# A linear-attention and mixture-of-experts layer: the inter-chunk product as a ninth term of the sum over d, and the clamp as a minimum on the reciprocal

## The diff under test

ACT copies `inter_ps` into a ninth column of `prod`, whose rows become nine long, so that the sum over d holds the inter-chunk part; the sum is written to PSUM (`num_ps`, beside `inter_ps`). The addition and the clamp on DVE go. The reciprocal reads the sum, and one instruction takes the minimum of the reciprocal and 1/DEN_MIN and multiplies. On PE, `inter` now stands ahead of `state` and `turn_o`; on ACT, the new copy stands between `copy_qT` and `copy_oT`. The sum over d waits for that copy.

```diff
@@ -121,9 +121,7 @@
         qk = sb("qk", [P, GROUP, 2 * D])
         v1 = sb("v1", [P, 2 * GROUP, H * HE])
         kv = sb("kv", [P, GROUP, KV])
-        prod = sb("prod", [P, KV])
-        num = sb("num", [P, H * HE])
-        den = sb("den", [P, H])
+        prod = sb("prod", [P, H * HE, HD + 1])
         rden = sb("rden", [P, H])
         o = sb("o", [P, 2, D])
         qT = sb("qT", [P, 2, P])
@@ -193,7 +191,7 @@
         pre_ps = B[2:5]
         state_ps = B[5][:, 0:H * HE]
         qT_ps = B[1][:, 0:P]
-        inter_ps = B[6][:, 0:H * HE]
+        inter_ps, num_ps = B[6][:, 0:H * HE], B[6][:, H * HE:2 * H * HE]
         y_ps, oT_ps = B[7][:, 0:D + E], B[7][:, 256:256 + P]
         fold_ps = B[7][:, 0:D + E]
         rank_ps = [B[7 if g == GROUPS - 1 else 0][:, 3 * D:3 * D + (GROUP + 1) * E] for g in range(GROUPS)]
@@ -223,13 +221,12 @@
         state_used = sem("state_used")
         inter_done = sem("inter_done")
         state_done = sem("state_done")
-        inter_used = sem("inter_used")
+        inter_added = sem("inter_added")
         o_done = sem("o_done")
         oTp_done = sem("oTp_done")
         oT_done = sem("oT_done")
         y_done = sem("y_done")
         summed = sem("summed")
-        den_done = sem("den_done")
         rden_done = sem("rden_done")
         y_used = sem("y_used")
 
@@ -572,6 +569,7 @@
             def inter(g, m):
                 n = GROUP * g + m
                 pe.wait_ge(qT_done, n + 1)
+                pe.wait_ge(state_used, n + 1)
                 after(pe, o_done, n)
                 pe.matmul(inter_ps, qT[:, m % 2, :], state_m[:, m % 2, :], start=True, stop=True)\
                   .then_inc(inter_done, 1)
@@ -647,8 +645,8 @@
                         project(g, m + 3)
                         fold_router()
                     if m == 1:
+                        inter(0, 0)
                         state(0, 0)
-                        inter(0, 0)
                         project(g, m + 3)
                         fold_output()
                     return
@@ -665,11 +663,11 @@
                         prefix(g, m - 1)
                 if isinstance(g, int) and g == 0 and m == 2:
                     pe.wait_ge(fold_used, 2)
+                if exists(g, m - 1):
+                    inter(g, m - 1)
+                    state(g, m - 1)
                 if exists(g, m - 2):
                     turn_o(g, m - 2)
-                if exists(g, m - 1):
-                    state(g, m - 1)
-                    inter(g, m - 1)
                 if route == 1:
                     ranks(g - 1)
                 if exists(g, m - 2):
@@ -775,6 +773,13 @@
                 ac.wait_ge(qTp_done, n + 1)
                 after(ac, inter_done, n - 1)
                 ac.copy(qT[:, m % 2, :], qT_ps).then_inc(qT_done, 1)
+
+            def add_inter(g, m):
+
+                n = GROUP * g + m
+                ac.wait_ge(inter_done, n + 1)
+                after(ac, summed, n)
+                ac.copy(prod[:, :, HD], inter_ps).then_inc(inter_added, 1)
 
             def copy_oT(g, m):
                 n = GROUP * g + m
@@ -859,6 +864,8 @@
                     keep_output()
                 if exists(g, m - 1) and not (g == 0 and m == 1):
                     copy_qT(g, m - 1)
+                if exists(g, m - 1):
+                    add_inter(g, m - 1)
                 if exists(g, m - 2):
                     copy_oT(g, m - 2)
                 if route == 1:
@@ -958,35 +965,30 @@
                     nh = h1 - h0
                     cols = nh * HE * HD
                     ve.tensor_tensor(
-                        prod[:, h0 * HE * HD:h1 * HE * HD].rearrange("p (h e d) -> p h e d", e=HE, d=HD),
+                        prod[:, h0 * HE:h1 * HE, 0:HD].rearrange("p (h e) d -> p h e d", e=HE),
                         pre_ps[b][:, 0:cols].rearrange("p (h e d) -> p h e d", e=HE, d=HD),
                         q[:, h0:h1, :].unsqueeze(2).to_broadcast([P, nh, HE, HD]), ALU.mult).then_inc(pre_used, 1)
                     between(b)
                 ve.wait_ge(pre_used, 3 * (n + 1))
-                after(ve, inter_used, n)
-                ve.tensor_reduce(num[:, :], prod[:, :].rearrange("p (c d) -> p c d", d=HD), AX.X,
-                                 ALU.add).then_inc(summed, 1)
+                ve.wait_ge(inter_added, n + 1)
+                after(ve, o_done, n)
+                ve.tensor_reduce(num_ps, prod[:, :, :], AX.X, ALU.add).then_inc(summed, 1)
                 between(3)
                 if n == 0:
                     features(g, m + 3)
                 if exists(g, m + 1):
                     mask_state(g, m + 1)
                 between(4)
-                ve.wait_ge(inter_done, n + 1)
+                between(5)
                 ve.wait_ge(summed, n + 1)
-                after(ve, o_done, n)
-                ve.tensor_tensor(inter_ps, inter_ps, num[:, :], ALU.add).then_inc(inter_used, 1)
-                between(5)
-                ve.wait_ge(inter_used, n + 1)
-                ve.tensor_scalar(den[:, :], heads(inter_ps)[:, :, HD], DEN_MIN, None, ALU.max).then_inc(den_done, 1)
+                ve.reciprocal(rden[:, :], heads(num_ps)[:, :, HD]).then_inc(rden_done, 1)
                 between(6)
-                ve.wait_ge(den_done, n + 1)
-                ve.reciprocal(rden[:, :], den[:, :]).then_inc(rden_done, 1)
                 between(7)
                 ve.wait_ge(rden_done, n + 1)
                 after(ve, oTp_done, n - 1)
-                ve.tensor_tensor(o[:, m % 2, :].rearrange("p (h d) -> p h d", d=HD), heads(inter_ps)[:, :, 0:HD],
-                                 rden[:, :].unsqueeze(2).to_broadcast([P, H, HD]), ALU.mult).then_inc(o_done, 1)
+                ve.scalar_tensor_tensor(out=o[:, m % 2, :].rearrange("p (h d) -> p h d", d=HD),
+                                        in0=rden[:, :].unsqueeze(2).to_broadcast([P, H, HD]), scalar=1.0 / DEN_MIN,
+                                        in1=heads(num_ps)[:, :, 0:HD], op0=ALU.min, op1=ALU.mult).then_inc(o_done, 1)
                 between(8)
 
             def by_token(t):
```

## What the kernel has to compute

```python
q = jax.nn.elu(x @ Wq.T) + 1.0            # 16 heads of 8
k = jax.nn.elu(x @ Wk.T) + 1.0
kv = jnp.einsum('blhd,blhe->blhde', k, v)
kv_cumsum = jnp.cumsum(kv, axis=1)
k_cumsum = jnp.cumsum(k, axis=1)
out = jnp.einsum('blhd,blhde->blhe', q, kv_cumsum)
normalizer = jnp.clip(jnp.einsum('blhd,blhd->blh', q, k_cumsum), 1e-06, None)
out = out / normalizer[..., None]
x = _layernorm(x + out @ Wo.T)
x = _layernorm(x + _L0_ffn_ref(x, ...))   # top 2 of 8 experts, gelu(gate0) * gate1
```

## Where the time went without the edit

| what | value |
|---|---|
| measured runs | 194.93, 195.1, 193.3 us (median 194.93) |
| the profiled execution | 193.94 us, its span 192.1 us |
| PE busy | 159.5 us (83% of the span) |
| DVE busy | 139.3 us (73%) |
| POOL busy | 133.1 us (69%) |
| ACT busy | 85.2 us (44%) |
| the product with q, line 960, 48 instructions | 23.8 us busy, mean 546 ns |
| the sum over d, line 967, 16 instructions | 21.6 us busy, mean 1353 ns |
| DVE busy from 24 to 84 us, in steps of 10 us | 9.72, 9.69, 9.79, 9.65, 9.79, 9.81 of 10 us |
| PE busy in the same steps | 9.73, 5.47, 9.39, 8.59, 9.28, 6.80 of 10 us |

### Its profile

One profiled execution on the slowest core, in us unless ns is written; L12 is line 12 of the kernel. 1 busy time (PEld: TensorE's weight loads), 2 busy tenths in 40 slices (PEclk: granted clock), 3 DMA queues, 4 the chain that ended last, 5 costly groups with the idle time before them and its releaser, 6 DMA issues.

```text
span 192.1 us, 3439 instructions
## 1 busy us (share of the span) xinstructions
PE 159.5 (83%) x824; PEld 118.7 (62%) x824; DVE 139.3 (73%) x486; ACT 85.2 (44%) x302; POOL 133.1 (69%) x119
## 2 busy tenths in 40 slices
PE   7998999829899789459585999979999999799900
PEld 5865665507565556336363876757888888589700
DVE  0289999999999999999767587554666666404760
ACT  2434676505453524127133355444666666400470
POOL 7587559987789888870775777777656665631760
PEclk9999999996999789995869699999999999999995
DMA  4896000000010000011610125465444111109541
GB/s 130 225 409 265 0 7 0 0 0 0 0 31 29 28 29 29 28 42 39 146 42 28 42 79 145 130 178 139 114 114 125 56 41 44 55 27 284 185 140 52
DMA packets 16659, 16.60 MB, mean 86 GB/s; under 512 B 2704, under 2 KB 14480, under 8 KB 16512
## 3 DMA queue, kind: packets, MB, share of 16 engines
q1 hardware_dynamic: 14336, 11.68, 20.7%
q0 software_dynamic: 2304, 4.69, 7.3%
HBM read 9.64 MB, written 6.73 MB: 85 GB/s over the span
## 4 chain that ended last, share of the span: by engine, by line
PE 32%; DVE 28%; issue 13%; DMA 7%; SPq 7%; POOL 6%; ACT 4%; DVEq 0%; POOLq 0%; ACTq 0%
DVE prod L960 8%; PE bank L718 7%; DVE num L967 4%; PE bank L704 4%; PE bank L547 3%; PE bank L706 3%; PE bank L705 3%; PE bank L726 3%; PE bank L562 3%; POOL zbuf L467 3%; DMA pl<-both 3%; DMA zin<-zbuf 2%; PE bank L695 2%; SPq L390 2%; PE bank L631 2%
## 5 line engine op out<-in xcount | busy, mean ns | idle before, releaser
L511 POOL DMA_INDIRECT both<-yout,zin x39 | 37.5, 961 | 17.0 <-DVE yout L1214 13.3
L448 POOL TENSOR_TENSOR kv<-v,qk 128x1152 f32<-128x1152 f32 x16 | 34.9, 2181 | 10.1 <-DVE qk L932 7.7
L467 POOL DMA_INDIRECT zbuf<-rows,slot x32 | 31.6, 988 | 14.4 <-issue 7.8
L562 PE MATMUL bank<-kv,C 128*128 128x432 f32 (+1 forms) x96 | 38.2, 539 | 0.0
L562 PEld LDWEIGHTS bank<-kv,C 128*128 128x128 f32 x96 | 19.2, 214 | 15.0 <-issue 14.3
L718 PEld LDWEIGHTS bank<-w_l,actT 128*128 128x128 f32 x156 | 21.0, 194 | 9.1 <-issue 8.9
L718 PE MATMUL bank<-w_l,actT 128*128 x156 | 25.3, 286 | 1.1 <-ACT actT L891 1.1
L1214 DVE COPY yout<-bank 128x128 f32<-128x128 f32 x39 | 11.3, 290 | 19.2 <-PE bank L718 19.1
L960 DVE TENSOR_TENSOR prod<-bank,qk 128x432 f32<-128x432 f32 (+1 forms) x48 | 23.8, 546 | 0.8 <-PE bank L562 0.8
L967 DVE TENSOR_REDUCE num<-prod 128x144 f32<-128x1152 f32 x16 | 21.6, 1353 | 0.5
L886 ACT ACTIVATE gelu<-bank 128x256 f32<-128x256 f32 x39 | 15.0, 384 | 15.6 <-PE bank L706 15.6
(11 more groups left out here) (130 smaller groups left out, 321.5 us busy)
## 6 DMA issues: line engine op xcount, KB each, us to landing
zin<-zbuf SPq DMA_DIRECT2D x39, 65.0 KB, 2.1
w_g<-in_gate_w SPq DMA_DIRECT2D x4, 512.0 KB, 7.3
pl<-both SPq DMA_DIRECT2D x8, 256.0 KB, 5.1
w_l<-in_lin_w SPq DMA_DIRECT2D x1, 1024.0 KB, 10.0
out<-pl SPq DMA_DIRECT2D x8, 128.0 KB, 1.8
both<-yout,zin POOLq DMA_INDIRECT x39, 2.4
zbuf<-pads SPq DMA_DIRECT2D x8, 65.0 KB
xTs<-in_xT SPq DMA_DIRECT2D x1, 512.0 KB, 6.0
```

What stands on the lines that cost most here:

```text
L448: pool.tensor_tensor(kv[:, s, :].rearrange("p (h e d) -> p h e d", e=HE, d=HD), a, b, ALU.mult).then_inc(kv_done, 1)
L467: pool.indirect_dma_start(zbuf, bass.IndirectOffsetOnAxis(ap=slot[:, g, r, j:j + 1].bitcast(U32), axis=0), rows[:, GROUP * g + j, r, :], N ...
L511: pool.indirect_dma_start(both, bass.IndirectOffsetOnAxis(ap=zin[:, b, D + 1:D + 2].bitcast(U32), axis=0), yout[:, b, :], None).then_inc(p ...
L562: pe.matmul(pre_ps[b][:, 0:c1 - c0], const("tri"), kv[:, s, c0:c1], start=True, stop=True)\
```

## A guess before measuring

DVE was taken to limit the 16 chunks, busy 9.6 of every 10 us from 24 to 84 us. Seven chunks at 0.4 us gave 2.8 us, less about 0.6 us: 194.9 to 192.7 us, range 190.4 to 195.0.

## Timing with the edit

The change made the kernel slower. Medians of 20 runs each: 194.28 us before, 196.81 us after. The forecast was 192.7 us, with a range of 190.4 to 195.0.

A forecast was written before the change was run, and what follows sets the result against it.

The forecast's parts named there:

- seven chunks: Chunks 0 to 2, 7, 8, 11 and 15, the only ones expected to gain: 0.4 us each, 2.8 us together.
- the price of the new chain at the ends: Last chunk, perhaps the first: inter on PE, ACT's copy and the sum end after the product, taking back about 0.6 us.
- The strongest way to the other side: Most chunks: ACT delivers the ninth column late, the sum waits some 0.5 us each, about 198 us; slower by over 1%: 0.12.
- The gain per chunk: DVE, chunks without routing: addition and clamp go, 0.54 us, less about 0.15 us for the longer sum; net 0.4 us.
- The sum grew: DVE's sum over d: nine columns instead of eight make its 1.35 us about 0.15 us longer.
- Strided writes of the product: DVE's product with q: it keeps its size, and its stride of nine was put at no cost.
- Chunks in which POOL splits weights: Chunks 3 to 6: POOL sets the pace, features take 1.03 instead of 0.41 us, a shorter DVE only waits longer.
- what DVE saves mostly reaches the end: After the last chunk: the experts follow when it is through, so DVE's saving should mostly reach the end; about 2.2 us net.

## Review

### Why the prediction was wrong

The prediction said: DVE limits the chunks; a plain chunk (one without routing) gets 0.4 us shorter, seven chunks 2.8 us; the new chain over PE and ACT takes back 0.6 us at the ends; the time falls by 2.2 us to 192.7. The kernel instead went from 194.28 to 196.81 us.

**The main cause is one wait in the first chunk.** DVE's first sum over d waited 2.87 us for ACT's copy into the ninth column. PE's product of q with the state of the earlier chunks (inter) was ready at about 13.2 us, but in ACT's fixed order the copy stood behind the activations of a later chunk's inputs, which wait for a projection on PE, and behind the copy of the output weights; it ran at 15.54 us. Nothing in the chunks took this up: the kernel was 2.7 us behind at the first sum (16.11 against 13.39 us) and 3.0 us behind when DVE, at the end of chunk 14, worked out the slot numbers, the places to which POOL scatters the tokens for the experts (93.46 against 90.42), and the profiled span is 3.2 us longer. In between, a second wait of 1.90 us in chunk 7 and the gains of the plain chunks nearly made each other up. With only that first copy moved ahead in ACT's order the kernel took 194.37 us, 2.4 us less in the medians; against the kernel before of the same batch the ratio fell from 1.0083 [1.0047, 1.0119] to 1.0044 [1.001, 1.0079], intervals that overlap. The kernel before, with only such a wait added to its first sum (2.18 us), became slower by 1.2%, interval 0.6 to 1.8% (194.87 against 193.41 us).

**The step that failed** was the price of the new chain at the ends. The prediction looked at it for the last chunk "and perhaps in the first" and put 0.6 us on both, from the length of inter and of the copy (0.3 us estimated, 0.42 measured). In the last chunk it cost nothing: the sum started when the product with q was done. In the first it cost 2.87 us, because the prediction did not follow ACT's order there. The rows to see it were those of the trace before: ACT copied the output weights at 15.30 us, and the first sum started at 13.39 us. The strongest way to the other side named the right mechanism (the ninth column delivered late by ACT's order) with the wrong extent: "some 0.5 us in each" of most chunks and 198 us, where it was 2.87 us once. The other long wait, 1.90 us in chunk 7, came from the chain on PE at a low clock.

**The gain per chunk was right.** From sum to reciprocal a plain chunk took 1.64 us instead of 2.03 us. The sum grew by 0.16 us for the 0.15 forecast. Strided writes of the product cost nothing, 547 against 546 ns. Chunks in which POOL splits weights gained nothing, as said: there the features ended only with POOL's instruction (1.13 us instead of the free 0.42).

**A second step failed: that what DVE saves mostly reaches the end.** With the first copy moved ahead the last division came 2.6 us earlier than in the kernel before, about the gain forecast, and yet the kernel took 194.37 us against 193.98, ratio 1.0044. In its trace those slot numbers came only 1.1 us earlier, and these lie on the chain that ended last: POOL's six scatters follow them, then its last roots for the layer norm, which started at once at 97.08 us, where before POOL had waited 0.48 us for the last chunk (98.68). So of the last chunk's 1.5 us no more than that 0.48 us counts. Two routing chunks lost time besides: a routing step that reads two tiles of SBUF took 0.50 instead of 0.18 us, and the first step of the table that assigns rows to the experts' tiles 1.11 instead of 0.66 us, both while POOL made an outer product, since DVE now arrived there earlier. The Trainium skill, "SBUF — State Buffer", section "SBUF: two separate sides", says that DVE with two SBUF inputs and GpSimd share a port pair that one holds for a whole instruction; these rows agree, and the division, which has one input in PSUM, took its 0.28 to 0.29 us while POOL split weights too.

Behind the slot numbers the experts' stage differs from execution to execution by more than the change is worth. From there to the end of the span it took 101.7 us before, 101.8 us after and 101.9 us with the first copy ahead, but 99.3 us in the kernel before with the wait added and 104.3 us in the version with idle products on PE in the middle of the chunks, all with the same experts' stage. Why is open.

**A tie that the prediction did not see:** the product shares a bank with the sum, so it may only be written once the chunk before is divided, and it then stands ahead of PE's way to the next prefix sums. Before, it waited for the same division, but DVE's sum did not wait for it. In the profiled run of the change PE's granted clock was 0.57 of full speed from 44 to 52 us, and chunk 7's sum waited 1.90 us. With the first copy moved ahead it waited 0.60 us at 0.79 of the clock (in a kernel whose padding stores, behind the chunks, were issued by ACT besides) and not at all at 1.00; with the product in a bank of its own as well, 0.28 us at 0.79. That last version took 192.61 us, ratio 0.9907 [0.9865, 0.9950] to the kernel before: about the gain that was forecast for the change. That the bank brings a gain the times show (1.0044 became 0.9907, in two batches); where in the kernel it arises they do not. How much chunk 7's wait costs stays open too: with the turned q moved ahead it was gone and the time was no less (196.92 us), and the idle products were tried only on kernels whose profiled executions did not have it. Open, last, is what the clock in the experts' first tiles adds; it was 0.71 from 100 to 108 us after and 0.88 before, differed from run to run in every version, and neither idle products nor moved stores isolated it.

### What to carry to other kernels

When work moves from a saturated engine to another, look up the new instruction's place in the other engine's program order at the first and the last iteration: what stands ahead of it there, and what that waits for. A removed instruction saves its step only where the next one was waiting for it, and only up to the last chunk whose result feeds the chain that ends last. Before an operand is tied to a new producer, see which buffers it shares: with the product in a bank of its own the version with the first copy ahead went from 0.4% slower than the kernel before to 0.9% faster.

### What the runs showed of the hardware

The same stretch from 44 to 52 us, after PE had waited about 2 to 3.7 us for a division, ran at a granted clock of 0.57 to 1.00 of full speed in different versions; with PE kept busy through the wait it was 1.00 in both kernels tried, up from 0.79 in the kernel before, and already 1.00 without that in the version with the first copy ahead. The six prefix products of a chunk took 3.57 us in the stretch at 0.57, 3.41 us in one at 0.79 and 2.10 us at 1.00. The kernel before, whose sum over d does not wait for inter, did not feel it (no wait of the sum at 0.79, nor at 0.59); with the ninth column it waited about 2 us at 0.57 to 0.63, 0.60 us at 0.79 and not at 1.00. DVE steps with two inputs in SBUF lasted until POOL's outer product was over (0.50 instead of 0.18 us, 1.11 instead of 0.66 us); the division, with one input in PSUM, took 0.28 to 0.29 us whether POOL was at work or not.
